# Issuing the loads of x from SyncE's queue in the recurrence stage of a two-layer recurrent kernel

## The chip, the cores and the metric

The program runs on all 8 cores of one Trainium2 chip, one batch element on each. Every core does the same work on its own data. The metric is the device time of the slowest core, in microseconds (us). The kernel before took 2994.97 us (median of three runs, 2989.03 to 2999.66).

## The reference

Two layers, each with a recurrence `s` and a gate `g` that multiply, and a residual. Cut to what matters here:

```
xn = layernorm(x)
s  = rg_lru(xn)                                  # gates by block-diagonal products, then a scan over time
g  = silu(gelu(xn @ T(W1).T + b1) @ T(W2).T + b2)   # T: ternary weights
x1 = x + s * g                                   # end of layer 0
xn = layernorm(x1)
s  = x1' + mamba2(layernorm(xn))                 # layer 1
g  = silu((silu(xn @ wg.T) * (xn @ wu.T)) @ wd.T)
out = x1 + s * g
```

A core has 4096 tokens of 1024 features. The change lies where `x1 = x + s * g` is made.

## The kernel before

The kernel is written engine by engine: each engine has a program in fixed order, and the programs meet at semaphores (counters that an instruction or a finished transfer raises and another waits for). Nothing reorders them. There are five stages, a to e: a makes the first product of layer 0's feed-forward part and its gates, b the second product, the recurrence and x1, c the projections of layer 1, d its scan and gated feed-forward part, e the output. TensorE goes through them in order.

Stage b, the recurrence stage, runs over 64 half tiles. Half tile g is 128 tokens (tile n = g // 2) by 512 of the 1024 features. The names used below:

- TensorE, `pe_b`: for each g 32 products of `h1s` (the hidden tile, two buffers) with `W2t` (L833), one small product for the bias (L836), and then four transposes of the recurrence's result `sv` for the half tile before (L816). Ahead of the products of an even g it waits for `h1s` to be loaded.
- ScalarE, `act_b`: Silu of the product into `gs` (L911, two buffers), which waits until GpSimd has used `gs` two half tiles earlier; beside it Exp and Ln for the recurrence, four heads of 128 features at a time.
- VectorE, `dve_b`: goes through 66 slots Q. In slot Q it multiplies `gs` of half tile Q-2 by the transposed `sv` (L875), and then does its share of the recurrence for the next 512 tokens: the first scan (L854, which reads `gva`), the second scan (L867), and two products and sums between them. One round of eight heads fills eight slots, each half round four. The last half tiles' slots hold the layer norm of stage c instead (L1103 to L1119).
- GpSimd, `pool_b`: in slot Q it adds `gs` of half tile Q-2 to the x that waits in `xr` (L767, three buffers), issues the store of the sum to x1 (L780), and then issues the load of x for half tile Q+1 into the same buffer (L773). That load may not overwrite the buffer before the store has read it, so it waits until the store has landed (`d_xo`). In every third slot it also issues a load of `Win`, which is cast on the way (L785). In slots 58 to 61 it computes two powers for the layer norm of stage c (L1015, L1017).
- SyncE, `sp_b`: its queue issues in slot Q the loads of `gva` (slots 2 and 6 of eight; they wait until VectorE has read the old values), of `sv` (slots 1 and 5), in odd slots the load of `h1s` for tile Q // 2 + 2 (it waits until TensorE is through half tile Q), and in slots 58 to 62 the loads of x1 for stage c.

An engine's queue is in order: an instruction that waits holds back all that stand behind it on that engine, transfers that it would issue among them.

Of the kernel before, what the change touches and what calls it, by code (L numbers as in the profile page):

```python
# [17 lines left out]
NC = 32  # L18
# [19 lines left out]
def build():  # L38
    nc = bass.Bass("TRN2", target_bir_lowering=False)

    def din(name, shape, dt=F32):
        return nc.dram_tensor(name, shape, dt, kind="ExternalInput").ap()
# [4 lines left out]
    def sem(name):  # L47
        return nc.alloc_semaphore(name)

    def sems(name, n):  # L50
        return [nc.alloc_semaphore(f"{name}{i}") for i in range(n)]

    x = din("x", [T, D])
# [23 lines left out]
    out = nc.dram_tensor("out", [T, D], F32, kind="ExternalOutput").ap()  # L77
# [54 lines left out]
    def at(name, off, shape, dt):  # L132
        assert LO + off + int(np.prod(shape[1:])) * {BF16: 2, F8: 1}.get(dt, 4) <= END, name
        return nc.alloc_sbuf_tensor_at(name, shape, dt, offset=LO + int(off))
# [24 lines left out]
    xr = [at(f"xr{i}", (66.5 + 2 * i) * K, [128, 512], F32) for i in range(3)]  # L159
# [67 lines left out]
    dve_set, dve_abs, dve_thr, dve_w1, dve_w2 = (sem(f"dve_{s}") for s in ("set", "abs", "thr", "w1", "w2"))  # L227
# [4 lines left out]
    d_gv, d_sv, d_h1, d_xr, d_xo = sems("d_gv", 2), sems("d_sv", 2), sems("d_h1l", 2), sems("d_xr", 3), sems("d_xo", 3)  # L232
# [492 lines left out]
    def sp_b_rec(e, Q):  # L725

        b, s = Q // 8, Q % 8
        if s == 6 and 0 <= b + 2 < NB:
            sp_b_gv(e, 8 * (b + 2))
        if s == 2 and 0 <= b + 1 < NB:  # L730
            sp_b_gv(e, 8 * (b + 1) + 4)
        if s in (1, 5) and 0 <= b + 1 < NB:
            sp_b_sv(e, 8 * (b + 1) + s - 1)

    def sp_b_h1(e, n):
        if n < NC:
            if n % 4 == 0:
                for j in range(4):
                    e.wait_ge(d_h[j], 16 * (4 * (n // 4) + 4))
            if n == 0:  # L740
                e.wait_ge(pe_ffn, 224)
            if n == 1:
                e.wait_ge(pe_gt, 128)
                for j in range(2):
                    e.wait_ge(d_gt[j], 16 * 28)
            if n >= 2:
                e.wait_ge(pe_dn, 2 * (n - 2) + 2)
            e.dma_start(out=h1s[n % 2][:], in_=h1_d[n]).then_inc(d_h1[n % 2], 16)

    def sp_b(e):  # L750
        for Q in range(64):
            sp_b_rec(e, Q)
            if Q % 2 == 1:
                sp_b_h1(e, Q // 2 + 2)
            if Q == 58:
                e.wait_ge(dve_r3, 3 * 64)
                sp_c_load(e, 0)
                sp_c_load(e, 1)
            if Q in (59, 60, 61, 62):
                sp_c_load(e, Q - 57)  # L760
        sp_c_xn(e, 3)

    def pool_b_x(e, g):
        if g >= 0:
            e.wait_ge(d_xr[g % 3], 16 * (g // 3 + 1))
            e.wait_ge(dve_gs, g + 1)
            e.tensor_add(xr[g % 3][:], xr[g % 3][:], gs[g % 2][:]).then_inc(pool_x, 1)  # L767

    def pool_b_load(e, g):
        if g < 2 * NC:  # L770
            if g >= 3:
                e.wait_ge(d_xo[g % 3], 16 * (g // 3))
            e.dma_start(out=xr[g % 3][:], in_=x[(g // 2) * 128:(g // 2 + 1) * 128, (g % 2) * 512:(g % 2 + 1) * 512]  # L773
                        ).then_inc(d_xr[g % 3], 16)

    def pool_b_out(e, g):
        if g >= 0:
            n, hf = g // 2, g % 2
            e.wait_ge(pool_x, g + 1)
            e.dma_start(out=x1_d[n * 128:(n + 1) * 128, hf * 512:(hf + 1) * 512], in_=xr[g % 3][:]).then_inc(d_xo[g % 3], 16)  # L780

    def pool_b_win(e, q):

        sl = slice((q % 2) * 2116, (q % 2 + 1) * 2116)
        e.dma_start(out=winb[q // 2][:, sl], in_=Win[(q // 2) * 128:(q // 2 + 1) * 128, sl]).then_inc(d_win, 16)  # L785

    def pool_b(e):
        e.wait_ge(dve_w2, 96)
        for g in range(3):
            pool_b_load(e, g)  # L790
        e.wait_ge(pe_ffn, 256)
        for j in range(4):
            e.wait_ge(d_h[j], 16 * 32)
        for Q in range(66):
            pool_b_x(e, Q - 2)
            if Q in (58, 59, 60, 61):
                pool_c_r(e, Q - 58)
            pool_b_out(e, Q - 2)
            if Q >= 2:
                pool_b_load(e, Q + 1)  # L800
            if Q % 3 == 1 and Q // 3 < 16:
                pool_b_win(e, Q // 3)

# [141 lines left out]
    def sp_c_load(e, n):  # L945
        if n < NC:
            if n >= 3:
                e.wait_ge(dve_c, 10 * (n - 3) + 10)
            for g in (2 * n, 2 * n + 1):
                e.wait_ge(d_xo[g % 3], 16 * (g // 3 + 1))  # L950
            e.dma_start(out=xc[n % 3][:], in_=x1_d[n * 128:(n + 1) * 128, :]).then_inc(d_xc[n % 3], 16)

    def sp_c_xn(e, n):
        if n % 4 == 3:
            e.wait_ge(dve_xt, n + 1)
            e.dma_start(out=xn_d[n // 4], in_=xT[:]).then_inc(d_xn, 16)
# [56 lines left out]
    def pool_c_r(e, n):  # L1013
        e.wait_ge(dve_c, 10 * n + 5)
        e.tensor_tensor(r_all[:, n:n + 1], ssm[:, 0:1], mhalf[:, 0:1], op=ALU.pow).then_inc(pool_c, 1)  # L1015
        e.wait_ge(dve_c, 10 * n + 7)
        e.tensor_tensor(ssm[:, 2:3], ssm[:, 1:2], mhalf[:, 0:1], op=ALU.pow).then_inc(pool_c, 1)  # L1017
# [604 lines left out]
    with nc.Block() as block:  # L1622
        @block.gpsimd
        def _(e):
            pool_constants(e)
            pool_a(e)
            pool_b(e)
            pool_c_prog(e)
            pool_d(e)

        @block.sync
        def _(e):
            sp_a(e)
            sp_b(e)
            sp_c(e)
            sp_d(e)
            sp_e(e)
# [63 lines left out]
```

## Time and profile before

| | |
|---|---|
| time, median of three runs | 2994.97 us (2989.03 to 2999.66) |
| span of the profiled execution (slowest core, core 1) | 2992.1 us |
| spans of the 8 cores | 2966.2 to 2992.1 us |
| busy share of the span | TensorE 95%, VectorE 54%, ScalarE 36%, GpSimd 10% |
| stage b on core 1, first product to first product of stage c | 610.31 to 1140.18 us |

The page gives the span of the profiled execution, from the first to the last instruction on its slowest core; its own time is not listed apart from it. The median of the three runs stands 2.9 us above that span. Busy time counts what an engine computes, not the issuing of transfers; an engine that waits for a transfer is idle in this table even if nothing else can go on. In the rows below, "<-" names what ended an idle time, and DMA stands for a transfer from its issue to its landing.

### The profile page before, as it was taken

How to read it: one execution, taken by the hardware profiler on the slowest of the kernel's cores; microseconds unless marked ns; L12 is line 12 of the kernel's file. 1: busy time of each engine (PE TensorE's matmuls, PEld its weight loads, DVE VectorE, ACT ScalarE, POOL GpSimd, SP SyncE). 2: the span in 40 equal slices, each digit the busy share in tenths (PEclk: the TensorE clock that was granted, in tenths of full speed). 3: DMA queues.
4: the chain of work that ended last, by engine and by line, in shares of the span. 5: the costliest groups of instructions: out<-in, count | busy, mean ns of one | idle time of the engine just before them, and what ended most of it. 6: DMA issues, size and time to landing. Idle time of an engine off the chain costs nothing.

```text
span 2992.1 us, 39924 instructions; the slowest of 8 cores (2966.2 to 2992.1 us)
## 1 busy us (share of the span) xinstructions
PE 2850.0 (95%) x14222; PEld 1336.0 (45%) x14222; DVE 1610.1 (54%) x2806; ACT 1087.9 (36%) x1719; POOL 304.8 (10%) x437
## 2 busy tenths in 40 slices
PE   2699999999999989999999999999999989999999
PEld 1244444444444434444444444444444434444444
DVE  4845576568767753444443556656666423333333
ACT  4655555754444333334434333343333200000000
POOL 1001111023233332111100000000000000000000
PEclk9999999999999999999999999999999999999999
DMA  9378887567667644554334476656767563433432
GB/s 291 103 246 269 265 268 247 189 193 224 220 197 226 198 158 135 146 149 121 118 110 134 126 175 175 163 156 158 182 160 181 143 150 136 149 127 136 149 127 85
DMA packets 250129, 515.06 MB, mean 172 GB/s; under 512 B 21585, under 2 KB 145233, under 8 KB 242642
## 3 DMA queue, kind: packets, MB, share of 16 engines
q1 hardware_dynamic: 214578, 408.93, 43.1%
q0 software_dynamic: 35360, 103.58, 14.8%
q8 instruction: 120, 1.97, 0.3%
q14 instruction: 71, 0.58, 0.1%
HBM read 359.88 MB, written 184.81 MB: 182 GB/s over the span
## 4 chain that ended last, share of the span: by engine, by line
PE 73%; DMA 12%; issue 4%; DVE 4%; POOL 3%; ACT 2%; SPq 2%; POOLq 0%; DVEq 0%; ACTq 0%
PE ps L519 13%; PE ps L1581 11%; PE ps L1377 10%; PE ps L1382 10%; DMA x<-xr 9%; PE ps L1592 7%; PE ps L1087 7%; PE ps L1061 7%; POOL xr L767 2%; SPq L404 2%; DMA hg<-hgs 1%; PE ps L1339 1%; PE ps L833 1%; DVE W1t L570 1%; PE ps L1343 1%
## 5 line engine op out<-in xcount | busy, mean ns | idle before, releaser
L519 PE MATMUL ps<-xnT,W1t 128*128 128x512 bf16 x2048 | 464.2, 383 | 16.0 <-DVE W1t L570 10.3
L833 PE MATMUL ps<-W2t,h1s 128*128 128x512 fp8e4 x2048 | 455.9, 381 | 0.0
L1581 PE MATMUL ps<-wd,hl 128*128 128x512 bf16 x1536 | 342.0, 379 | 0.0
L519 PEld LDWEIGHTS ps<-xnT,W1t 128*128 128x128 fp8e4 x2048 | 201.7, 98 | 251.5 <-issue 27.4
L833 PEld LDWEIGHTS ps<-W2t,h1s 128*128 128x128 bf16 x2048 | 200.8, 98 | 230.3 <-issue 4.6
L1465 DVE TENSOR_TENSOR hgs<-sg,ps 128x512 bf16<-128x512 bf16 x192 | 131.9, 687 | 306.0 <-PE ps L1382 190.4
L1523 ACT ACTIVATE sg<-ps 128x512 bf16<-128x512 f32 x192 | 111.6, 597 | 439.0 <-PE ps L1377 425.7
L704 ACT ACTIVATE hst<-ps,b1s 128x512 bf16<-128x512 f32 x256 | 173.2, 689 | 187.4 <-PE ps L519 187.3
L1592 PE MATMUL ps<-wo,yl 128*128 128x512 bf16 x1024 | 231.5, 379 | 0.0
L1581 PEld LDWEIGHTS ps<-wd,hl 128*128 128x128 bf16 x1536 | 150.3, 98 | 181.2
L1061 PE MATMUL ps<-uT,win 128*128 128x512 bf16 x1024 | 227.8, 381 | 0.0
L1087 PE MATMUL ps<-win,uT 128*128 128x512 bf16 x1024 | 227.0, 381 | 0.0
L1610 DVE TENSOR_TENSOR sx<-sx,ps 128x512 f32<-128x512 f32 x64 | 44.0, 687 | 336.4 <-PE ps L1592 336.4
L1620 ACT ACTIVATE gx<-ps 128x512 f32<-128x512 f32 x64 | 38.2, 597 | 512.6 <-PE ps L1581 512.6
L1382 PE MATMUL ps<-xg,wub 128*128 128x512 bf16 x768 | 183.1, 382 | 10.1 <-DVE hgs L1465 10.1
L1377 PE MATMUL ps<-xg,wga 128*128 128x512 bf16 x768 | 183.4, 382 | 6.0 <-ACT sg L1523 5.1
L1382 PE MATMUL ps<-xg,wua 128*128 128x512 bf16 x768 | 183.3, 382 | 0.0
L1377 PE MATMUL ps<-xg,wgb 128*128 128x512 bf16 x768 | 182.0, 380 | 0.2 <-ACT sg L1523 0.2
L1187 DVE TENSOR_TENSOR xst<-ps,bx 128x512 bf16<-128x512 f32 x128 | 86.8, 689 | 152.3 <-DMA xs<-xst 76.6
L1592 PEld LDWEIGHTS ps<-wo,yl 128*128 128x128 bf16 x1024 | 100.2, 98 | 120.8
L1087 PEld LDWEIGHTS ps<-win,uT 128*128 128x128 bf16 x1024 | 100.0, 98 | 118.8 <-issue 2.9
L1061 PEld LDWEIGHTS ps<-uT,win 128*128 128x128 bf16 x1024 | 99.5, 98 | 117.1 <-issue 2.2
(197 smaller groups left out, 3412.5 us busy)
## 6 DMA issues: line engine op xcount, KB each, us to landing
h<-hst SPq DMA_DIRECT2D x128, 256.0 KB, 3.9
wst<-W2T POOLq DMA_DIRECT2D x64, 512.0 KB, 6.6
h1s<-h SPq DMA_DIRECT2D x32, 1024.0 KB, 6.7
gt<-thx SPq DMA_DIRECT2D x56, 512.0 KB, 4.3
hg<-hgs SPq DMA_DIRECT2D x48, 512.0 KB, 4.8
hl<-hg SPq DMA_DIRECT2D x32, 768.0 KB, 6.4
xt<-x SPq DMA_DIRECT2D x32, 512.0 KB, 6.2
wbp<-W1T SPq DMA_DIRECT2D x16, 1024.0 KB, 28.5
```

Source lines behind the costliest of these rows:

```text
L519: i = e.matmul(psum[fbank(n)][:], W1t[dc][:, ft * 128:(ft + 1) * 128], xnT[b % 2][:, dc, :], start=(dc == 0), stop=(dc == 7))
L704: e.activation(hst[p % 4][:, :, ft % 2, :], psum[fbank(n)].rearrange("p (c t) -> p c t", t=128), AF.Gelu, bias=b1s[:, ft:ft + 1])._wait_ge ...
L833: e.matmul(psum[g % 4][:], H[:, f, :], W2t[f][:, hf * 512:(hf + 1) * 512], start=(f == 0), stop=False)
L1061: i = e.matmul(P[:], winb[dc][:, s * 128:(s + 1) * 128], U[:, dc, :], start=(dc == 0), stop=(dc == 7))
L1087: i = e.matmul(P[:], U[:, dc, tt * 128:(tt + 1) * 128], winb[dc][:, 2048 + fb * 512:2048 + (fb + 1) * 512], start=(dc == 0), stop=(dc == 7))
L1187: e.tensor_add(xst[fb % 2][:], psum[xs_q[i] % 5][:], bx[:, fb * 512:(fb + 1) * 512])._wait_ge(pe_xs, i + 1).then_inc(dve_xs, 1)
L1377: t = e.matmul(psum[i % 2][:], wg[dc][:, ft * 128:(ft + 1) * 128], X[:, dc, :], start=(dc == 0), stop=(dc == 7))
L1382: t = e.matmul(psum[2 + i % 2][:], wu[dc][:, ft * 128:(ft + 1) * 128], X[:, dc, :], start=(dc == 0), stop=(dc == 7))
L1465: e.tensor_mul(hgs[j][:, :, ft % 4, :], sg[i % 2].rearrange("p (c t) -> p c t", t=128), psum[2 + i % 2].rearrange("p (c t) -> p c t", t=12 ...
L1523: e.activation(sg[i % 2][:], psum[i % 2][:], AF.Silu, scale=1.0 / 127.0)._wait_ge(pe_g, i + 1).then_inc(act_g, 1)
L1581: t = e.matmul(psum[4 + g % 4][:], hl[i][:, f, :], wd[f][:, sl], start=(f == 0), stop=(f == 23))
L1592: t = e.matmul(psum[g % 4][:], yl[i][:, f, :], wo[f][:, sl], start=(f == 0), stop=(f == 15))
```

## The change

The 64 loads of x leave GpSimd's program and enter SyncE's. The first three stand ahead of SyncE's slots; the load for half tile Q+1 stands at the end of slot Q, as it did on GpSimd. The wait for the store is the same one. Waits, buffers, sizes and all other instructions are unchanged.

```
     def sp_b(e):
+        for g in range(3):
+            sp_b_x(e, g)
         for Q in range(64):
             sp_b_rec(e, Q)
...
+            if Q >= 2:
+                sp_b_x(e, Q + 1)
+    def sp_b_x(e, g):
+        if g < 2 * NC:
+            if g < 3:
+                e.wait_ge(dve_w2, 96)
+            if g >= 3:
+                e.wait_ge(d_xo[g % 3], 16 * (g // 3))
+            e.dma_start(out=xr[g % 3][:], in_=x[(g // 2) * 128:(g // 2 + 1) * 128, (g % 2) * 512:(g % 2 + 1) * 512]
+                        ).then_inc(d_xr[g % 3], 16)
     def pool_b(e):
         e.wait_ge(dve_w2, 96)
-        for g in range(3):
-            pool_b_load(e, g)
...
             pool_b_out(e, Q - 2)
-            if Q >= 2:
-                pool_b_load(e, Q + 1)
```

GpSimd's order in the first slots of stage b, before (`xr_173` to `xr_175` are the three buffers, `x<-xr` is the store to x1):

```order
L767 TENSOR_TENSOR xr_173<-xr_173,gs_176 128x512 [waits d_xr0,dve_gs]
L780 DMA x<-xr_173 128x512 [waits pool_x]
L773 DMA xr_173<-x 128x512 [waits d_xo0]
L767 TENSOR_TENSOR xr_174<-xr_174,gs_177 128x512 [waits d_xr1,dve_gs]
L780 DMA x<-xr_174 128x512 [waits pool_x]
L773 DMA xr_174<-x 128x512 [waits d_xo1]
```

The same slots with the change (line numbers moved by some):

```order
L780 TENSOR_TENSOR xr_173<-xr_173,gs_176 128x512 [waits d_xr0,dve_gs]
L786 DMA x<-xr_173 128x512 [waits pool_x]
L780 TENSOR_TENSOR xr_174<-xr_174,gs_177 128x512 [waits d_xr1,dve_gs]
L786 DMA x<-xr_174 128x512 [waits pool_x]
L780 TENSOR_TENSOR xr_175<-xr_175,gs_176 128x512 [waits d_xr2,dve_gs]
L786 DMA x<-xr_175 128x512 [waits pool_x]
```

The wait for the landing of a store (`d_xo`) has left GpSimd's queue: the next addition follows the issue of the store.

SyncE's order in slots 0 to 7, before:

```order
L723 DMA sv_180<-gt 128x4x512
L748 DMA h1s_190<-h 128x4096 [waits pe_dn]
L717 DMA gva<-gt 128x4x512 [waits d_gt0,d_gt1,dve_r3]
L748 DMA h1s_191<-h 128x4096 [waits pe_dn]
L723 DMA sv_180<-gt 128x4x512
L748 DMA h1s_190<-h 128x4096 [waits d_h0,d_h1,d_h2,d_h3,pe_dn]
L717 DMA gva<-gt 128x4x512 [waits d_gt0,d_gt1,dve_r3]
L748 DMA h1s_191<-h 128x4096 [waits pe_dn]
```

With the change, from slot 1 to the load of `h1s` in slot 7:

```order
L748 DMA h1s_190<-h 128x4096 [waits pe_dn]
L717 DMA gva<-gt 128x4x512 [waits d_gt0,d_gt1,dve_r3]
L756 DMA xr_173<-x 128x512 [waits d_xo0]
L748 DMA h1s_191<-h 128x4096 [waits pe_dn]
L756 DMA xr_174<-x 128x512 [waits d_xo1]
L756 DMA xr_175<-x 128x512 [waits d_xo2]
L723 DMA sv_180<-gt 128x4x512
L748 DMA h1s_190<-h 128x4096 [waits d_h0,d_h1,d_h2,d_h3,pe_dn]
L756 DMA xr_173<-x 128x512 [waits d_xo0]
L717 DMA gva<-gt 128x4x512 [waits d_gt0,d_gt1,dve_r3]
L756 DMA xr_174<-x 128x512 [waits d_xo1]
L748 DMA h1s_191<-h 128x4096 [waits pe_dn]
```

The loads of `gva`, `sv` and `h1s` now stand behind waits for a store that GpSimd issues.

The end of SyncE's slots, from the load of `h1s` in slot 57, with the change (`xc<-x` loads x1 for stage c):

```order
L748 DMA h1s_190<-h 128x4096 [waits pe_dn]
L756 DMA xr_174<-x 128x512 [waits d_xo1]
L953 DMA xc_216<-x 128x1024 [waits dve_r3,d_xo0,d_xo1]
L953 DMA xc_217<-x 128x1024 [waits d_xo2,d_xo0]
L756 DMA xr_175<-x 128x512 [waits d_xo2]
L748 DMA h1s_191<-h 128x4096 [waits pe_dn]
L953 DMA xc_218<-x 128x1024 [waits d_xo1,d_xo2]
L756 DMA xr_173<-x 128x512 [waits d_xo0]
L953 DMA xc_216<-x 128x1024 [waits dve_c,d_xo0,d_xo1]
L756 DMA xr_174<-x 128x512 [waits d_xo1]
```

Before, the four rows of L756 were not among them.

## Rows read from the trace of the kernel before

**Rows 1.** The page, chain that ended last: shares of the span by line.

```profile
PE ps L519 13%; PE ps L1581 11%; PE ps L1377 10%; PE ps L1382 10%; DMA x<-xr 9%; PE ps L1592 7%; PE ps L1087 7%; PE ps L1061 7%; POOL xr L767 2%; SPq L404 2%; DMA hg<-hgs 1%; PE ps L1339 1%; PE ps L833 1%; DVE W1t L570 1%; PE ps L1343 1%
```

**Rows 2.** The same chain in order of time, core 1: start us, us, what.

```profile
683.34 0.54 POOL xr L773
683.99 1.59 POOL xr L767
686.12 2.97 DMA x<-xr
```

**Rows 3.** Waits of core 1, 600 to 1145: total us, times, longest us.

```profile
POOL xr L773 <- DMA x<-xr: 295.2, 60, 9.4
ACT gs L911 <- POOL xr L767: 236.5, 36, 11.6
DVE gs L875 <- ACT gs L911: 102.9, 18, 8.5
...
DVE ssm L1108 <- POOL r_all L1015: 17.9, 4, 13.0
```

**Rows 4.** GpSimd's additions, line 767: ns min/median/max, first and last start.

```profile
L767 POOL TENSOR_TENSOR xr<-xr,gs x64: 1257/1280/1863, 628.2 to 1143.2; 128x512 f32<-128x512 f32 x64
```

**Rows 5.** TensorE, core 1, in order of time: start us, us, instructions [idle before].

```profile
610.31 7.07 PE L833 MATMUL ps<-W2t,h1s 128*128 128x512 fp8e4 x32
...
624.96 0.66 PE L816 MATMUL ps<-idf,sv 128*128 128x128 f32 x4
...
632.77 0.66 PE L816 MATMUL ps<-idf,sv 128*128 128x128 f32 x4
...
889.01 0.45 PE L816 MATMUL ps<-idf,sv 128*128 128x128 f32 x1 [3.20 <-DVE sv L867]
889.25 9.81 PE L833 MATMUL ps<-W2t,h1s 128*128 128x512 fp8e4 x32
...
1103.38 1.01 PE L1033 MATMUL ps<-idb,ub 128*128 128x128 bf16 x8 [12.31 <-DVE ub L1119]
...
1140.18 1.89 PE L1052 MATMUL ps<-uT,win 128*8 128x512 bf16 x8
```

**Rows 6.** TensorE, core 3: start and end of stage b.

```profile
612.47 7.07 PE L833 MATMUL ps<-W2t,h1s 128*128 128x512 fp8e4 x32
...
1139.48 1.89 PE L1052 MATMUL ps<-uT,win 128*8 128x512 bf16 x8
```

**Rows 7.** Spans and granted clock by core.

```profile
core 3: 2989.6 us, clock 0.991
```

**Rows 8.** VectorE, core 1, in order of time.

```profile
627.13 0.66 DVE L875 TENSOR_TENSOR gs<-gs,ps 128x512 f32<-128x512 f32 x1
...
652.14 0.68 DVE L875 TENSOR_TENSOR gs<-gs,ps 128x512 f32<-128x512 f32 x1
...
658.44 0.66 DVE L875 TENSOR_TENSOR gs<-gs,ps 128x512 f32<-128x512 f32 x1
...
670.40 1.28 DVE L854 TENSOR_TENSOR_SCAN cl<-gva,car,par 128x512 f32<-128x512 f32 x1
...
689.46 0.66 DVE L875 TENSOR_TENSOR gs<-gs,ps 128x512 f32<-128x512 f32 x1
...
754.10 0.66 DVE L875 TENSOR_TENSOR gs<-gs,ps 128x512 f32<-128x512 f32 x1
```

**Rows 9.** GpSimd, core 1, in order of time: one issue of a store.

```profile
655.11 0.58 POOL L780 DMA_DIRECT2D x<-xr  x1 [0.56 <-POOL xr L767]
```

**Rows 10.** SyncE's queue, core 1, in order of time: one issue of a load.

```profile
656.89 0.36 SPq L717 DMA_DIRECT2D gva<-gt  x1
```

**Rows 11.** DMA issues, 620 to 1060: count, KB each, median us to landing.

```profile
gva<-gt SPq DMA_DIRECT2D x13, 1024.0 KB, 7.4
x<-xr POOLq DMA_DIRECT2D x52, 256.0 KB, 5.3
xr<-x POOLq DMA_DIRECT2D x51, 256.0 KB, 4.3
```

## The prediction made before the run

> **What bounds the kernel now.** I read the chain that ended last first, then cut it to the recurrence stage. On the whole span the chain goes through TensorE's products, but 9% of it, some 270 us, is the store `x<-xr`, and 2% GpSimd's addition [rows 1]. In order of time the chain in stage b is one pattern: addition, store, issue of the next load, addition [rows 2]. The reader is to see that GpSimd does little (an addition of 1.28 us per half tile) and is still the pace-maker: it waited 295.2 us in 60 pieces, 4.9 us each, at L773, for the store that it had just issued [rows 3]. Between 628.2 and 1143.2 it made 63 steps, 8.17 us each [rows 4].
>
> TensorE's own pace is the second number. From one group of transposes to the next it takes 632.77 - 624.96 = 7.81 us per half tile when nothing waits [rows 5]. So GpSimd falls behind by up to 0.36 us a half tile. Its lag goes up the line by the two `gs` buffers: ScalarE waited 236.5 us for the addition, VectorE 102.9 us for ScalarE [rows 3], and in the end TensorE for VectorE: 3.20 us ahead of the transposes at 889.01, after which 32 products took 9.81 us and not 7.07; and 12.31 us at 1103.38, ahead of the first transposes for stage c [rows 5]. That last wait is GpSimd's too: VectorE had stood still for the power L1015, up to 13.0 us at a time [rows 3].
>
> What is there to gain is therefore not 295 us but the time that TensorE loses. Stage b took 1140.18 - 610.31 = 529.9 us on core 1 [rows 5]. Without any wait it is 64 x 7.81 = 499.8 us, plus eight sets of transposes for stage c: 1.01 us for one at the clock after the stall [rows 5], half of it, 0.5 us, at the full one, 4.0 us in all. 529.9 - 503.8 = 26.1 us is the ceiling on core 1. On core 3, the other slow core, the stage took 1139.48 - 612.47 = 527.0 us, the ceiling is 23.2 us [rows 6].
>
> **The change part by part.**
>
> *GpSimd.* Per half tile the issue of the load (0.54 us, [rows 2]) and the wait of 4.9 us go. What is left is 8.17 - 0.54 - 4.9 = 2.7 us, against a pace of 7.81. It will wait for VectorE's `gs` each time, and the addition comes as soon as the product is there. This is the gain; all the rest is what may take some of it back.
>
> The row shows 4.9 us of waiting and 0.54 us of issuing per load on one in-order queue [rows 2, 3]. The Trainium skill ("DMA: Bandwidth & Descriptors", "Issuing engines are not separate DMA queues") says that issuing from another engine saves only the sequencer's time to start the transfer, since all transfers run on the same 16 engines. By that rule alone 0.54 us is saved, GpSimd comes to 7.63 us, just under TensorE's 7.81, and the lag would still stop growing. By the row the wait leaves as well, because what is behind it in the queue, the next addition, does not need the load; I go by the row.
>
> *The loads themselves.* A load may start once its store has landed. From an addition to the next use of the same buffer are three half tiles, 23.4 us. Needed: 1.28 for the addition, 0.56 + 0.58 to the end of the store's issue, 5.3 for the store, 4.3 for the load [rows 4, 9, 11], 12.0 us. 11 us are spare; an `h1s` wait ahead of it on SyncE can cost one half tile, 7.81. So x is not late. Cost 0, at worst a few us at the start, where the first three loads are now issued after 610 and not a stage earlier; their first use is at 628.2.
>
> *SyncE's queue: h1s and sv.* In slot Q the queue now waits for the store of half tile Q-2, which lands within a half tile of TensorE's end of Q-1. The `h1s` load in an odd slot waits for TensorE's end of Q, later than that. `h1s` and `sv` have a half tile or more of room. Cost 0; if stores were 8 us later, `h1s` would begin to stop TensorE.
>
> *SyncE's queue: gva.* This is the tight one. Slot 5 holds the wait for the store of half tile 3; the load of `gva` in slot 6 stands behind it. VectorE's product for half tile 3 is at 652.14 and its store is issued at 655.11 [rows 8, 9]; before, `gva` was issued at 656.89 without regard to it [rows 10]. With the change it is issued when the store has landed and one x load has been issued: 655.11 + 5.3 + 0.9 = 661.3, 4.4 us later (0.9 is an estimate: two issues at 0.36 [rows 10] and the time between them). It lands 7.4 us on, at 668.7; VectorE's scan wants it at 670.40 [rows 8, 11]. In the median it is 1.7 us in time. Some of the 13 later loads will be late by a little. From below: 0. From above, with the longest store wait of 9.4 us [rows 3] each time, 2.4 us a load, 13 x 2.4 = 31 us of VectorE's time.
>
> *What VectorE allows.* Without GpSimd's wait VectorE and TensorE set the pace together. VectorE's half round, from 627.13 to 658.44, with GpSimd prompt, took 31.31 us; TensorE needs 4 x 7.81 = 31.24 [rows 5, 8]. VectorE starts with 632.77 - 627.13 = 5.6 us in hand: the scans that those transposes need were done before the product at 627.13. 13 more half rounds at 0.07 us cost it 0.9 us, and late `gva` loads of 0.5 us on average 6.5 us: 7.4 against 5.6 in hand. I take 2 us as lost.
>
> *The end of the stage.* From slot 58 the x loads, the x1 loads for stage c and the last `h1s` load stand in one queue, and a store waits on GpSimd behind the powers for the layer norm. The 12.31 us shrink, since GpSimd is no longer late; some waiting for these chains stays. From 0 to 12.31; I take 3.
>
> Sum: 26.1 - 2 - 3 = 21.1 us on core 1, 2992.1 to 2971.0; 23.2 - 5 = 18.2 on core 3, 2989.6 [rows 7] to 2971.4. Stages c to e follow TensorE and move up by as much. The median of the runs is 2.9 us above the profiled span, so 2971.4 + 2.9 = 2974 us, 0.7% less.
>
> **The rivals.**
>
> *VectorE takes over.* All 64 additions stay, and VectorE's half rounds were not always 31.31: the two from 689.46 to 754.10 took 32.32 each [rows 8], long before TensorE first had to wait. If that is the pace, 13 half rounds lose 13 x 1.08 = 14.0 us, 5.6 are in hand, 8.4 reach TensorE, and two stalls bring 2.7 us each of slow products (9.81 - 7.07) [rows 5], the end 3: 17 us are lost again, 9 gained, 2986 us. For it: the parity of the two paces. Against: the half round with GpSimd prompt is the short one. The Trainium skill ("SBUF — State Buffer", "Who interferes with whom") says that the two engines share a pair of ports and the later one is blocked for a whole instruction; by it 64 additions still cost VectorE time, which these rows contain already.
>
> *The queue turns into the wait: slower.* One mechanism: the load of `gva` is held in SyncE's queue by the store, and VectorE's scan waits for it. Store and `gva` load together may take 670.40 - 655.11 - 0.9 = 14.4 us; the medians sum to 12.7 [rows 11]. At 9.4 + 7.4 = 16.8 us on average each half round is 2.4 us longer: 31 us, less 5.6 in hand, plus three stalls of slow products, 8, plus 3 at the end, is 37 lost against 26 now: 3005 us. It turns slower beyond about 16.5 us. Against: the load then runs with less beside it than before, when `h1s` was issued half a us ahead.
>
> *Nothing changes.* Additions could wait for x, or the stall could return at the seam to stage c, 12.31 us as now, with most of the rest: 2995 us. The spare time of x speaks against it.
>
> **How the numbers follow.** The forecast, 2974 us, has a chance of 0.60; VectorE as the bound 0.25; no change 0.06; slower by `gva` 0.09. A measurement of this kernel can tell about 0.3%, 9 us. The forecast is faster by that but for 0.02; of the second case, at the limit, half (0.12) is faster and half within. So faster 0.70, same 0.02 + 0.13 + 0.06 = 0.21, slower 0.09. Range: all 26 us gained and the lowest of the runs, 6 us under the median, give 2963; upwards the second case with the same spread, 2992.
>
> **What would show it.** GpSimd's wait for `x<-xr` is gone, and its additions wait for VectorE's product each time. ScalarE's Silu waits for TensorE and hardly for L767's successor. TensorE's stage b takes 505 to 512 us. If VectorE's first scan waits for `gva` in several half rounds, the tight term was too small; if TensorE still waits for VectorE's second scan with no such waits, VectorE is the bound; if TensorE waits at the first transposes for stage c, the end was.

## The result and the profile after

The changed kernel takes 2970.69 us in the median of four runs (2970.21 to 2974.42). Beside it, on the same chip, the kernel before had 2994.97 us in the median of three (2989.03 to 2999.66). The ratio, which is taken over the runs and not from these two medians, is 0.9924, with a 95% interval of 0.9901 to 0.9946: faster by 0.8%, more than a measurement of this kernel is uncertain. The forecast was 2974 us. (Runs in which one die is disturbed, such as one of 3150 us of the kernel before, are left out of every time and ratio here.)

The profiled execution took 2970.21 us; its slowest core is now core 5, with a span of 2968.7 us. First the chain that ended last, from the page of the kernel after: shares of the span by engine, then by line.

```profile
PE 86%; DVE 4%; DMA 4%; SPq 2%; ACT 2%; issue 2%; POOL 0%; DVEq 0%; ACTq 0%; POOLq 0%
PE ps L835 13%; PE ps L519 12%; PE ps L1583 11%; PE ps L1379 11%; PE ps L1384 11%; PE ps L1594 7%; PE ps L1089 7%; PE ps L1063 7%; SPq L404 1%; PE ps L818 1%; PE ps L1341 1%; DMA hg<-hgs 1%; PE ps L1345 1%; DVE W1t L570 1%; DMA wbp<-W1T 1%
```

The store `x<-xr`, 9% of the span in [rows 1], is gone from it, GpSimd stands at 0%, and the products of stage b (L833 before, L835 now, 1% then) lead the list with 13%. The chain now runs through stage b on TensorE.

The waits of core 5 in stage b, 600 to 1125 us, answer to [rows 3]. Columns: who waits for whom, total us, times, longest us.

```profile
POOL xr L780 <- DVE gs L877: 310.0, 63, 10.8
...
ACT gs L913 <- POOL xr L780: 81.3, 16, 9.1
...
DVE cl L856 <- DMA gva<-gt: 13.5, 5, 9.4
...
PE ps L818 <- DVE sv L869: 0.8, 1, 0.8
```

GpSimd still waits some 300 us, but for VectorE's product and no longer for its own store. ScalarE waits for the addition 81.3 us in place of 236.5 (46.9 on core 1, the core of [rows 3]). TensorE waits for VectorE once, 0.8 us. The store's landing is now waited for in SyncE's queue (the same view, same stretch):

```profile
SPq L755 <- DMA x<-xr: 352.6, 58, 12.2
```

So the wait is no shorter; what has changed is what stands behind it.

TensorE on core 5, in order of time (start us, us, instructions), answers to [rows 5]: start and end of stage b.

```profile
614.32 7.07 PE L835 MATMUL ps<-W2t,h1s 128*128 128x512 fp8e4 x32
...
1119.01 1.89 PE L1054 MATMUL ps<-uT,win 128*8 128x512 bf16 x8
```

The stage takes 504.7 us. The same on core 1, where [rows 5] gave 529.9 us, with the first transposes for stage c (L1035) between:

```profile
607.79 7.07 PE L835 MATMUL ps<-W2t,h1s 128*128 128x512 fp8e4 x32
...
1076.10 0.61 PE L1035 MATMUL ps<-idb,ub 128*128 128x128 bf16 x8
...
1111.46 1.89 PE L1054 MATMUL ps<-uT,win 128*8 128x512 bf16 x8
```

That is 503.7 us; the prediction's floor was 503.8. Where 12.31 us of waiting stood ahead of these transposes, no idle time is listed now. Over the eight cores the stage takes 503.7 to 508.2 us, against 515.4 to 529.9 before. The 500 us from 615 to 1115 in one line per core: stretch, length, busy us (and instructions) of TensorE, its weight loads, VectorE, ScalarE, GpSimd, then granted clock, DMA share, GB/s. Core 1 before:

```profile
615.00:1115.00 500.00, 479.09 (x2268) 221.44 (x2266) 369.96 (x538) 209.82 (x323) 156.21 (x197) 0.98 0.67 204
```

and core 1 and core 3 after:

```profile
615.00:1115.00 500.00, 500.00 (x2416) 232.92 (x2416) 382.59 (x557) 221.72 (x348) 142.61 (x150) 1.00 0.68 211
...
615.00:1115.00 500.00, 497.49 (x2401) 231.26 (x2399) 384.24 (x559) 222.87 (x349) 140.75 (x148) 1.00 0.67 211
```

TensorE is busy all the time on four cores, and loses 0.3 to 2.5 us on the other four.

### The profile page after: what moved, and what is told of

Read it like the earlier page. It is cut to its first block, busy times and chain, and to the rows that moved or that the text cites. A ratio compares the mean times of both kernels' runs of the same rounds, so it can differ in the third digit from the quotient of the medians.

```text
span 2968.7 us, 39927 instructions; the slowest of 8 cores (2947.9 to 2968.7 us)
## 1 busy us (share of the span) xinstructions
PE 2845.3 (96%) x14222; PEld 1333.5 (45%) x14222; DVE 1614.0 (54%) x2806; ACT 1090.2 (37%) x1719; POOL 278.2 (9%) x373
## 4 chain that ended last, share of the span: by engine, by line
PE 86%; DVE 4%; DMA 4%; SPq 2%; ACT 2%; issue 2%; POOL 0%; DVEq 0%; ACTq 0%; POOLq 0%
PE ps L835 13%; PE ps L519 12%; PE ps L1583 11%; PE ps L1379 11%; PE ps L1384 11%; PE ps L1594 7%; PE ps L1089 7%; PE ps L1063 7%; SPq L404 1%; PE ps L818 1%; PE ps L1341 1%; DMA hg<-hgs 1%; PE ps L1345 1%; DVE W1t L570 1%; DMA wbp<-W1T 1%
## 5 line engine op out<-in xcount | busy, mean ns | idle before, releaser
L519 PE MATMUL ps<-xnT,W1t 128*128 128x512 bf16 x2048 | 465.9, 384 | 16.4 <-DVE W1t L570 10.3
L835 PE MATMUL ps<-W2t,h1s 128*128 128x512 fp8e4 x2048 | 452.5, 379 | 0.0
L835 PEld LDWEIGHTS ps<-W2t,h1s 128*128 128x128 bf16 x2048 | 200.1, 98 | 227.6 <-issue 0.2
L1594 PEld LDWEIGHTS ps<-wo,yl 128*128 128x128 bf16 x1024 | 100.2, 98 | 120.8
L1089 PEld LDWEIGHTS ps<-win,uT 128*128 128x128 bf16 x1024 | 100.2, 99 | 119.5 <-issue 4.1
```

The costliest lines, as they stand in the source:

```text
L519: i = e.matmul(psum[fbank(n)][:], W1t[dc][:, ft * 128:(ft + 1) * 128], xnT[b % 2][:, dc, :], start=(dc == 0), stop=(dc == 7))
L835: e.matmul(psum[g % 4][:], H[:, f, :], W2t[f][:, hf * 512:(hf + 1) * 512], start=(f == 0), stop=False)
L1089: i = e.matmul(P[:], U[:, dc, tt * 128:(tt + 1) * 128], winb[dc][:, 2048 + fb * 512:2048 + (fb + 1) * 512], start=(dc == 0), stop=(dc == 7))
L1594: t = e.matmul(psum[g % 4][:], yl[i][:, f, :], wo[f][:, sl], start=(f == 0), stop=(f == 15))
```

## The experiments

The theory: GpSimd's queue runs in order, and the wait for the store's landing stood ahead of the next addition; the gain is that this wait left that queue. The rivals: the gain comes from SyncE issuing the loads, or from the order of the transfers; and `gva`, now behind the store in SyncE's queue, takes part of the gain back.

### The load stays on GpSimd, one slot later (e1_late_on_gpsimd)

Built on the kernel before. The load for half tile Q is issued in slot Q, when its store had a whole slot to land; SyncE's queue is untouched.

```
-            if Q >= 2:
-                pool_b_load(e, Q + 1)
+            if Q >= 3:
+                pool_b_load(e, Q)
```

> The loads of x stay on GpSimd's queue as in the kernel before, but each is issued one slot later: in slot Q the load for half tile Q, which waits for the store of half tile Q-3, issued a slot earlier, and not for the one just issued. Theory (the gain is the wait for the landing that left GpSimd's in-order queue): GpSimd waits under 0.5 us per half tile for stores, its step without waiting for VectorE is some 3.3 us, TensorE's stage b takes 503 to 508 us on every core, the time is 2968 to 2976 us, as with the loads on SyncE. Rival (what counts is which queue issues the loads and moves them, or the 0.54 us of issuing): at least half of the gain is missing, 2980 us or more, and TensorE waits in stage b for 10 us or more on the slow cores.

Measured: 2969.09 us, ratio 0.991 (0.9881 to 0.9939). Waits of core 2, the slowest, 600 to 1125 us:

```profile
POOL xr L767 <- DVE gs L875: 262.4, 62, 12.5
...
ACT gs L911 <- POOL xr L767: 94.9, 19, 8.1
...
POOL xr L773 <- DMA x<-xr: 2.5, 3, 1.5
```

The wait at L773 falls from 295.2 us to 2.5 us, though the load stays where it was issued from. GpSimd in order of time:

```profile
649.19 1.57 POOL L767 TENSOR_TENSOR xr<-xr,gs 128x512 f32<-128x512 f32 x1 [5.20 <-DVE gs L875]
651.31 0.56 POOL L780 DMA_DIRECT2D x<-xr  x1 [0.54 <-POOL xr L767]
651.86 0.54 POOL L773 DMA_DIRECT2D xr<-x  x1
...
657.63 1.58 POOL L767 TENSOR_TENSOR xr<-xr,gs 128x512 f32<-128x512 f32 x1 [4.68 <-DVE gs L875]
```

The issue of the load follows the store's at once, and the next addition waits for VectorE. From 615 to 1115 us TensorE is busy 500.00 of 500 us on all eight cores, and stage b takes 503.7 us on each. So the whole gain is to be had without SyncE. The Trainium skill ("DMA: Bandwidth & Descriptors", "Issuing engines are not separate DMA queues") has it that another issuing engine saves no more than the sequencer's time to start a transfer; this run agrees, since the 0.54 us on GpSimd or off it make no difference in time.

### The wait put back on GpSimd (e2_wait_stays)

The changed kernel, and GpSimd waits for the store as before, but issues no load:

```
             pool_b_out(e, Q - 2)
+            if 2 <= Q < 63:
+                e.wait_ge(d_xo[(Q + 1) % 3], 16 * ((Q + 1) // 3))
```

> The changed kernel, with the loads on SyncE, but GpSimd still waits for the landing of the store at the place where it waited before; only the issue of the load is gone from its queue. GpSimd's step would be 8.17 - 0.54 = 7.63 us on average against TensorE's 7.81. Theory (the wait counts): single steps run from 5 to 12 us with the store's landing and none can be made up ahead, so a lag of several us stays; ScalarE again waits over 150 us for the addition, TensorE loses 8 to 20 us in stage b, 2978 to 2990 us. Rival (the issuing time of 0.54 us that brought GpSimd over TensorE's pace was enough): stage b at 503 to 508 us, 2968 to 2976 us.

Measured: 3000.2 us, ratio 1.0009 (0.9997 to 1.002). The gain is gone altogether. Waits of core 1, the slowest, 600 to 1160 us:

```profile
POOL xr L780 <- DMA x<-xr: 225.1, 40, 8.8
ACT gs L915 <- POOL xr L780: 215.3, 32, 10.1
...
POOL win L791 <- DMA x<-xr: 82.1, 15, 7.8
...
DVE cl L858 <- DMA gva<-gt: 52.6, 13, 8.4
```

The first two lines are those of [rows 3] again; GpSimd waits for stores 225.1 + 82.1 = 307 us. But the run is slower than the 2978 to 2990 us expected, and the last line suggests why: VectorE waits for `gva` 13 times, and the store behind which it stands takes 6.7 us in the median on this core (3.7 in the changed kernel). Two things are mixed, which the last experiment takes apart.

### The x load ahead of nothing (e3_gva_first)

The changed kernel, with the load of half tile Q issued in slot Q behind the `gva` and `sv` loads, not at the end of slot Q-1 ahead of them:

```
             sp_b_rec(e, Q)
+            if Q >= 3:
+                sp_b_x(e, Q)
...
-            if Q >= 2:
-                sp_b_x(e, Q + 1)
```

> The changed kernel, but SyncE issues each load of x after the load of gva or sv of the next slot, so gva no longer stands behind the store of the half tile before. Theory (late gva loads and VectorE's half round of 31.56 us against TensorE's 31.24 use up the 5.6 us that VectorE has in hand): VectorE waits for gva only at the start of the stage (one wait, some 9 us), its half rounds are all 31.5 to 31.7 us, and TensorE loses under 1 us in stage b on all cores, where the changed kernel loses 0 to 2.5; the time is the same to within 3 us, 2966 to 2974. Rival (VectorE's lag comes from the additions alone, gva has no part in it): the single waits of 0.4 to 1.5 us for gva vanish but TensorE still loses up to 2.5 us on some cores.

Measured: 2971.37 us, ratio 0.9912 (0.9891 to 0.9933). Waits of core 4, the slowest, 600 to 1125 us:

```profile
POOL xr L780 <- DVE gs L877: 305.5, 63, 11.5
...
DVE cl L856 <- DMA gva<-gt: 9.5, 1, 9.5
```

Only the first load of the stage is waited for; the late ones are gone, and TensorE is busy 500.00 of 500 us on all cores. VectorE's half rounds on core 4 are still 31.56 us, so the additions alone don't use up what it has in hand. In time the run is the same as the changed kernel, as e1 is: three orders of the loads, one gain, so the order of the transfers isn't what brings it. What late `gva` loads cost there, 0 to 2.5 us of TensorE's waiting on a core, shows in the traces and is below what the times can tell.

### The load held for one store more (e4_one_store_more)

The changed kernel, in which the load waits for the store after its own too. It presses on the point that the prediction called tight:

```
             if g >= 3:
                 e.wait_ge(d_xo[g % 3], 16 * (g // 3))
+                if g < 57:
+                    e.wait_ge(d_xo[(g - 2) % 3], 16 * ((g - 2) // 3 + 1))
```

> The changed kernel, but up to half tile 56 the load of x on SyncE waits in addition for the store of the following half tile, one slot later than needed, so that what stands behind it in the queue is held longer. Theory (gva is the tight load behind it): gva is issued some 6.5 us later, its landing is 15.1 us after VectorE's product and not 12.5, VectorE waits for gva in nearly every half round, 2 to 4 us each, a half round takes 34 to 35 us, TensorE loses 30 to 45 us in stage b, 3000 to 3016 us, slower than the kernel before. Rival (SyncE's queue has room to spare): 2968 to 2976 us, no waits for gva beyond those of the changed kernel. Second rival (h1s is what becomes late): TensorE waits ahead of the products of even half tiles for the load of h1s, and VectorE does not wait for gva.

Measured: 3033.48 us, ratio 1.012 (1.0097 to 1.0142): slower, and by more than the expected 3000 to 3016 us. Waits of core 3, the slowest, 600 to 1125 us:

```profile
DVE cl L858 <- DMA gva<-gt: 78.9, 13, 10.1
...
PE ps L837 <- DMA h1s<-h: 33.6, 12, 5.4
```

One round of it in order of time, VectorE's product, GpSimd's store, SyncE's two loads, VectorE's scan:

```profile
663.01 0.66 DVE L879 TENSOR_TENSOR gs<-gs,ps 128x512 f32<-128x512 f32 x1
...
665.68 0.56 POOL L788 DMA_DIRECT2D x<-xr  x1 [0.54 <-POOL xr L782]
...
672.65 0.33 SPq L758 DMA_DIRECT2D xr<-x  x1
673.18 0.37 SPq L717 DMA_DIRECT2D gva<-gt  x1
...
680.98 1.28 DVE L858 TENSOR_TENSOR_SCAN cl<-gva,car,par 128x512 f32<-128x512 f32 x1 [5.47 <-DMA gva<-gt]
```

The scan waits 5.47 us for `gva`. From product to scan 18.0 us pass, where 15.1 were expected: here the store took 7 us, with `h1s` issued beside it at 663.46. Behind `gva` in the queue `h1s` is late as well, 33.6 us at TensorE, which the expected sum had left out: what its second rival named comes on top of what its theory did. A store can hold `gva` until VectorE waits; the price expected for it was too low.

### The addition cut to 32 columns (e5_small_add)

```
-            e.tensor_add(xr[g % 3][:], xr[g % 3][:], gs[g % 2][:]).then_inc(pool_x, 1)
+            e.tensor_add(xr[g % 3][:, 0:32], xr[g % 3][:, 0:32], gs[g % 2][:, 0:32]).then_inc(pool_x, 1)
```

The other 480 columns of the sum are left out.

> The changed kernel with GpSimd's addition cut to 32 of its 512 columns (the rest of x + s * g is left out, so x1 is wrong in those columns; every wait, store and load stays). Theory (VectorE's half round of 31.56 us, against the 31.31 of the prediction, is made by the four additions that run beside it): VectorE's sum over sv (L867) takes 0.43 us in every half tile and not 1.37 in three of four, the four minima some 1.4 and not 2.50; the half round falls to TensorE's 31.24, VectorE waits for TensorE's transposes now and then, and TensorE loses nothing in stage b on any core: 503.7 us. Rival (31.56 is VectorE's own work and the round trip to ScalarE): half rounds stay at 31.5 us and more.

Measured in a single run: 2969.19 us. VectorE on the slowest core, core 4, in order of time:

```profile
653.56 0.43 DVE L867 TENSOR_SCALAR sv<-sv 128x512 f32<-128x512 f32 x1
...
660.05 0.69 DVE L877 TENSOR_TENSOR gs<-gs,ps 128x512 f32<-128x512 f32 x1 [2.38 <-PE ps L818]
660.65 1.48 DVE L872 TENSOR_SCALAR gva<-gva 128x512 f32<-128x512 f32 x4
...
691.30 0.69 DVE L877 TENSOR_TENSOR gs<-gs,ps 128x512 f32<-128x512 f32 x1 [2.38 <-PE ps L818]
```

In the changed kernel, core 5, the same stretch reads:

```profile
655.49 0.68 DVE L877 TENSOR_TENSOR gs<-gs,ps 128x512 f32<-128x512 f32 x1
...
656.81 1.38 DVE L867 TENSOR_SCALAR sv<-sv 128x512 f32<-128x512 f32 x1
...
660.13 0.43 DVE L867 TENSOR_SCALAR sv<-sv 128x512 f32<-128x512 f32 x1
...
661.79 0.66 DVE L877 TENSOR_TENSOR gs<-gs,ps 128x512 f32<-128x512 f32 x1
662.37 2.50 DVE L872 TENSOR_SCALAR gva<-gva 128x512 f32<-128x512 f32 x4
...
693.35 0.66 DVE L877 TENSOR_TENSOR gs<-gs,ps 128x512 f32<-128x512 f32 x1
```

Without the full addition the half round is 691.30 - 660.05 = 31.25 us and its product waits 2.38 us for TensorE; with it, 693.35 - 661.79 = 31.56 us, and the product there waits for nothing. The four minima (L872) take 1.48 us against 2.50, L867 0.43 against 1.38 where it meets an addition. Single half rounds vary in this run, from 29.53 to 32.98 us, but the first 13 average 31.24, TensorE's pace, and TensorE is busy 500.00 of 500 us on all cores. So it is the additions that make VectorE's half round 0.3 us longer than TensorE's.

### The wait put back, with gva out of the way (e6_wait_gva_first)

The edits of e3_gva_first and e2_wait_stays together: the wait stands on GpSimd, and `gva` does not stand behind a store.

> The kernel in which SyncE issues each load of x after gva or sv of the next slot, with GpSimd's wait for the landing of its store put back in place. Against the earlier run with that wait, late gva loads (52.6 us of VectorE's waits there) are taken out, so what is left is the wait on GpSimd alone, without the issue of 0.54 us. Theory (the wait alone takes the gain back): GpSimd waits over 250 us for stores, ScalarE over 150 us for the addition, VectorE for gva once; TensorE loses 12 to 26 us in stage b, 2984 to 2998 us. Rival (in that run it was the late gva loads): TensorE loses under 5 us, 2968 to 2976 us.

Measured: 2984.32 us, ratio 0.9951 (0.9904 to 0.9997). By the middle of the interval somewhat under half of the gain is lost. Waits of core 5, the slowest, 600 to 1160 us:

```profile
POOL xr L780 <- DMA x<-xr: 214.4, 40, 8.6
ACT gs L915 <- POOL xr L780: 205.6, 32, 13.6
...
DVE cl L858 <- DMA gva<-gt: 27.9, 7, 9.4
...
PE ps L837 <- DMA h1s<-h: 11.3, 4, 4.4
```

TensorE loses 16.4 of the 500 us from 615 to 1115 on this core, 5 to 12 on six others, and nothing on core 2, where the same view reads:

```profile
POOL xr L780 <- DMA x<-xr: 139.5, 28, 8.8
POOL win L791 <- DMA x<-xr: 56.6, 15, 6.6
...
ACT gs L915 <- POOL xr L780: 19.7, 3, 8.6
```

There one wait for a store, where the store ended it, is (139.5 + 56.6) / 43 = 4.6 us, on core 5 (214.4 + 81.8) / 55 = 5.4. With the 2.7 us that the prediction had left of GpSimd's step this makes 7.3 us, under TensorE's 7.81, and 8.1, over it. On core 2 the wait costs nothing, and on core 5 stage b takes 526.4 us, 22.7 more than on core 2. The stores land in 4.5 us in the median there and in 6.0 here; which is cause and which is effect no run shows.

The separation is not clean, since `gva` and `h1s` are still late at times. Core 4 comes nearest to it: there VectorE waits for `gva` as little as in the changed kernel,

```profile
DVE cl L858 <- DMA gva<-gt: 10.5, 3, 7.5
```

10.5 us against 10.1, yet ScalarE waits 170.3 us for the addition, and stage b takes 511.8 us against 503.7, of which late `h1s` loads are 3.9. Over the eight cores stage b takes 504.8 us in the mean in the changed kernel and 503.7 in e3; with the wait put back it is 531.3 (e2) and 515.3 (e6), and it was 524.8 before. So the wait is a cost of its own, some 12 us with the late `h1s` loads in it, and with `gva` behind the stores it costs more than twice as much; how the loss in e2 divides to the microsecond stays open.

## Why the prediction came out as it did

**The mechanism held.** GpSimd waits for VectorE's product 63 times, no addition waits for x, and stage b went from 529.9 to 503.7 us on core 1. e1 and e2 show that it is the place of the wait: with the wait moved and the queue kept the whole gain is there; with the queue moved and the wait kept there is none. One sign came out weaker than named: ScalarE was hardly to wait for the addition, and waits 46.9 to 100.2 us over the cores. The addition now waits for VectorE's product itself, and in e1, with 94.9 us of this wait on core 2, TensorE loses nothing.

**The side remark failed.** The prediction said that by the rule of the Trainium skill ("DMA: Bandwidth & Descriptors", "Issuing engines are not separate DMA queues") alone GpSimd would come to 7.63 us, just under 7.81, and the lag would still stop growing. In e2 and e6 GpSimd has just that queue, the wait without the issue, and on their slowest cores ScalarE waited over 200 us for the addition; only on core 2 of e6 did the lag stay away. What failed is the length of the wait, kept at 4.9 us from [rows 3]: on core 5 it was 4.8 us before and 5.4 in e6, which uses up the 0.54 us saved. The step stands so near the pace that the mean of one run didn't decide it.

**`gva` was sized too dearly.** Taken: 13 loads 0.5 us late, 6.5 us. Measured on core 5: five waits, one of them (9.4 us) the first load of the stage, the other four 13.5 - 9.4 = 4.1 us in all. The issue follows the product faster than predicted (GpSimd and SyncE's queue, core 5, for the product at 655.49 above):

```profile
656.32 1.58 POOL L780 TENSOR_TENSOR xr<-xr,gs 128x512 f32<-128x512 f32 x1 [5.21 <-DVE gs L877]
658.45 0.57 POOL L786 DMA_DIRECT2D x<-xr  x1 [0.55 <-POOL xr L780]
...
661.97 0.33 SPq L756 DMA_DIRECT2D xr<-x  x1
662.50 0.37 SPq L717 DMA_DIRECT2D gva<-gt  x1
```

7.0 us, where 661.3 - 652.14 = 9.2 had been worked out. The term that was off most is the store, 5.3 us in [rows 11], now 4.0 in the median (core 5, DMA issues 620 to 1060: count, KB each, median us to landing):

```profile
x<-xr POOLq DMA_DIRECT2D x55, 256.0 KB, 4.0
...
gva<-gt SPq DMA_DIRECT2D x13, 1024.0 KB, 7.6
```

Why stores land sooner was not tested.

**VectorE's half round was sized too low.** 31.31 us, from one half round of [rows 8], was taken for the state with a prompt GpSimd; it is 31.56, so 13 half rounds use 4.2 us, not 0.9. Three of four L867 and the minima meet an addition in every half round. The two errors nearly cancel, which is luck: 4.2 + 4.1 = 8.3 us on core 5, against 7.4 predicted. What VectorE had in hand was sized too low as well: on core 5 its first product is at 630.22 and the second transposes at 636.77, 6.6 us and not 5.6. TensorE lost 0.8 us there (2 were taken), and 2.5 us on cores 0 and 3; on core 0 the 32 products behind the longest wait also took 8.76 us in place of 7.07, at a mean granted clock of 0.87 from 1012 to 1025 us, in part at the lower of its two levels, and stage b took 508.2 us. "VectorE takes over" was thus near, but at 31.56 us and not at its 32.32.

**The end of the stage cost nothing** where 3 us were taken: with GpSimd's lag gone, here and in e1, TensorE doesn't wait ahead of the transposes for stage c within the stage on any core.

**The sum.** Stage b on core 1 was to take 529.9 - 21.1 = 508.8 us and took 503.7. The step from the stage to the span was looser: stages c to e were to move up by as much as stage b gained, no more and no less, and core 1 was forecast at 2971.0 and ended at 2953.6, since besides these 5.1 us it began stage b 2.5 us sooner and spent 9.8 us less behind it; core 5 became the slowest, with 2968.7. The cores' spans now lie between 2947.9 and 2968.7 us, with stage b equal to 4.6 us, so most of what separates them lies in other stages, where nothing was tried. The median stands 2.0 us above the profiled span, not 2.9. The forecast of 2974 us has mis-sized terms of a few us that fell partly against each other. That the gain would come, and by which wait, was not luck; that the total came within 3.3 us, with another core the slowest, is in part.

**The slower rival** was rightly taken as possible: in e4 `gva` is issued 673.18 - 663.01 = 10.2 us after the half round's last product, in the changed kernel 662.50 - 661.79 = 0.7, and e4 is 1.2% slower. Its price of 2.4 us a half round is not tested by this, since e4 holds `gva` for a store more than the rival did: there the half rounds took 4 to 8 us more than 31.56, with `h1s` late in the same queue as well. By the rival's own terms the point from which it is slower is 16.0 us, not 16.5: 13 x 1.6 - 5.6 + 8 + 3 = 26.

## What to carry to other kernels

When an engine that does little sets the pace, look for a wait for its own transfer in its in-order queue, and what stands behind it; moving that wait by one slot, or to a queue with room, is worth the time that the bounding engine loses, not the time waited. Before moving it, list what will stand behind it in the new place with the spare time of each; here the list held `gva`, late in 4 of 13 loads on core 5. A step just below the pace gives no safety if it holds a transfer: in e6 waits of 4.6 us cost nothing on one core, and with waits of 5.4 us stage b was 23 us longer on another.

## What the runs showed of the hardware that was not expected

An addition on GpSimd slows VectorE, and is slowed. In the rows of the changed kernel the addition runs from 656.32 to 657.90, and L867, 0.43 us by itself, from 656.81 to 658.19, 1.38 us; the addition takes 1.58 us in place of 1.28. It is the same all through the stage on core 5: L867 takes 1.37 to 1.39 us 41 times and 0.43 us 15 times; the addition takes 1.56 to 1.58 us where it runs beside L866 and L867, and 1.30 beside the minima, which it slows. In 500 us VectorE is busy 382 to 386 us in the changed kernel and 331 to 334 with the addition cut to 32 columns: some 50 us for 64 additions, 0.8 us each. The Trainium skill ("SBUF — State Buffer", "Who interferes with whom") tells of a pair of ports that the two engines share, where the later one is blocked for a whole instruction; L867, which starts in the addition and ends 0.3 us after it, agrees with that.

The median landing time of the same store of 256 KB was 4.4 to 5.3 us over the cores before, 3.4 to 4.6 in the changed kernel and 5.2 to 6.7 in e2, though all three move the same tensors. No run tells why.
